# The last batch's turned context is loaded after the first batch's attention output

## The diff under test

One wait more ahead of one load: the turned context of batch 3 waits for the fourth `attend` of batch 0, besides the keys-times-values product of batch 2.

```diff
             def load_ctxT(a):
                 if freed[a]:
                     after(kvs_mm, freed[a])
+                if a == 3:
+                    after(av_mm, GROUPS)
                 load(ctxT_in[a][:, :, 0:P], ctxT[a, :, :, :], ctxT_loaded[a])
```

## The program it belongs to

```python
def _L0_xattn_ref(q, k, v):          # q = layernorm(x), k = v = ctx
    qh, kh, vh = ...                  # 8 heads of 16, 1024 positions
    qh = softmax(qh, axis=3)
    kh = softmax(kh, axis=1)          # over the 1024 positions
    kvs = einsum('bnhd,bnhe->bhde', kh, vh)
    return einsum('bnhd,bhde->bnhe', qh, kvs)

x = x + tanh(g_xattn[0]) * _L0_xattn_ref(layernorm(x), ctx, ctx)
x = x + tanh(g_ffn[0])   * low_rank_experts(layernorm(x))     # top 16 of 64
x = x + tanh(g_xattn[1]) * _L1_xattn_ref(layernorm(x), ctx, ...)   # window of 16
x = x + tanh(g_ffn[1])   * quantized_ffn(layernorm(x))
```

## The kernel as it stood

| | |
|---|---|
| median of 3 runs | 247.77 us (246.39 to 248.06) |
| the profiled execution's own time | 248.29 us |
| its span, slowest core (of 243.2 to 246.5 us) | 246.5 us |
| PE, DVE, ACT, POOL busy | 86%, 60%, 50%, 31% |
| granted clock of TensorE, mean of each core | 0.977 to 0.985 |

### Its profile

One profiled execution on the slowest core, in us unless ns is written; L12 is line 12 of the kernel. 1 busy time (PEld: TensorE's weight loads), 2 busy tenths in 40 slices (PEclk: granted clock), 3 DMA queues, 4 the chain that ended last, 5 costly groups with the idle time before them and its releaser, 6 DMA issues.

```text
span 246.5 us, 8369 instructions; the slowest of 8 cores (243.2 to 246.5 us)
## 1 busy us (share of the span) xinstructions
PE 211.1 (86%) x3738; PEld 145.7 (59%) x3762; DVE 147.7 (60%) x292; ACT 123.3 (50%) x190; POOL 76.2 (31%) x104
## 2 busy tenths in 40 slices
PE   5597797999989939999979999899899998767772
PEld 5247676744387938578547786357697665433330
DVE  0674651450049753238974534817798879399994
ACT  2047141717658504593456762787692433384520
POOL 1000696101103350202363330253603406167005
PEclk9999999999999965999999999999999999999999
DMA  6989981999460300017400000000000100102004
GB/s 144 272 291 287 361 260 40 157 153 178 158 196 4 87 6 3 1 13 279 183 3 5 3 3 0 3 0 3 3 5 7 47 5 5 45 3 85 0 0 170
DMA packets 9299, 21.35 MB, mean 87 GB/s; under 512 B 672, under 2 KB 4896, under 8 KB 8624
## 3 DMA queue, kind: packets, MB, share of 16 engines
q1 hardware_dynamic: 8832, 17.68, 22.4%
q0 software_dynamic: 432, 3.15, 8.0%
HBM read 21.87 MB, written 2.10 MB: 97 GB/s over the span
## 4 chain that ended last, share of the span: by engine, by line
PE 65%; DVE 9%; issue 7%; DMA 6%; POOL 5%; SPq 4%; ACT 3%; DVEq 0%
PE half_a L885 10%; PE half_b L938 10%; PE half_a L902 7%; PE half_b L959 6%; DMA agk<-in_AwT 6%; POOL colsum L392 5%; PE half_a L798 4%; PE half_b L798 4%; SPq L299 4%; PE half_a L938 3%; PE half_b L902 3%; PE half_b L988 3%; DVE am L1420 2%; PE half_a L959 2%; PE half_b L996 2%
## 5 line engine op out<-in xcount | busy, mean ns | idle before, releaser
L938 PE MATMUL half_b<-k_pad,q_exp 64*64 64x32 f32 x768 | 24.8, 220 | 2.1 <-issue 1.3
L938 PEld LDWEIGHTS half_b<-k_pad,q_exp 64*64 64x64 f32 x768 | 23.4, 135 | 4.7 <-issue 4.7
L423 POOL TENSOR_TENSOR probs<-probs,p_rs 128x512 f32<-128x512 f32 x12 | 12.4, 1048 | 38.8 <-DVE p_rs L1378 38.8
L959 PE MATMUL half_b<-pT,v_exp 32*32 32x32 f32 x1536 | 17.9, 199 | 6.1 <-issue 6.0
L959 PEld LDWEIGHTS half_b<-pT,v_exp 32*32 32x32 f32 x1536 | 15.9, 110 | 9.2 <-issue 8.3
L403 POOL TENSOR_SCALAR ve<-ssq 128x1 f32<-128x1 f32 x14 | 3.0, 218 | 50.1 <-ACT passed L555 49.8
L885 PE MATMUL half_a<-agk,norm_own 128*128 128x288 f32 x64 | 18.2, 439 | 0.0
L625 ACT ACTIVATE q_exp<-half_b,q_bias,q_scale 128x512 f32<-128x512 f32 x24 | 16.4, 790 | 2.9 <-PE half_b L798 2.9
L1256 DVE TENSOR_REDUCE k_nmax<-ctx_in 128x1 f32<-128x1024 f32 x4 | 4.9, 1217 | 19.3 <-DMA ctx_in<-in_ctx 19.3
L555 ACT ACTIVATE passed<-rows_x,nm 128x1024 f32<-128x1024 f32 x14 | 16.1, 1147 | 0.4
L885 PEld LDWEIGHTS half_a<-agk,norm_own 128*128 128x128 f32 x64 | 13.0, 208 | 4.2 <-issue 1.0
(11 more groups left out here) (236 smaller groups left out, 474.5 us busy)
## 6 DMA issues: line engine op xcount, KB each, us to landing
row_const<-in_rows SPq DMA_DIRECT2D x1, 2304.0 KB, 13.1
ctx_in<-in_ctx SPq DMA_DIRECT2D x4, 512.0 KB, 6.9
rows_x<-in_x SPq DMA_DIRECT2D x4, 512.0 KB, 13.2
agk<-in_AwT SPq DMA_DIRECT2D x1, 2048.0 KB, 14.8
bw<-in_BwT SPq DMA_DIRECT2D x1, 2048.0 KB, 22.1
out<-rows_x SPq DMA_DIRECT2D x8, 256.0 KB, 2.1
ctxT_own<-in_ctxT SPq DMA_DIRECT2D x3, 512.0 KB, 8.8
norm_own<-in_xT SPq DMA_DIRECT2D x3, 512.0 KB, 6.6
```

Of the source, the lines that this page charges most:

```text
L423: G.tensor_tensor(w, w, scale.unsqueeze(2).broadcast_to([P, TPB, 2 * HD]), ALU.mult).then_inc(w_done, 1)
L938: mm = nc.tensor.matmul(ps[c, i * 2 * HD:(i + 1) * 2 * HD], q_exp[b][c, t, :], k_pad[b % 2][c, t * HD:(t + 2) * HD], start=False, stop=(i ...
L959: mm = nc.tensor.matmul(ps[c, i * 2 * HD:(i + 1) * 2 * HD], v_exp[b][c, t, :], pT[b][c, t, :], start=True, stop=True)
```

## A guess before measuring

The prediction took TensorE, with engine handshakes and not transfers, to bound the stretch where the change acts. No work removed and no later start summed to 0 us on the path: 247.6 us, between 246.0 and 249.2 us.

## Timing with the edit

Run time went down by 0.79%.

| | before | after |
|---|---|---|
| median of 20 runs of each | 247.97 us | 245.78 us |
| ratio after to before, 95% interval | | 0.9921, 0.9897 to 0.9945 |
| the profiled execution's own time | 248.29 us | 244.3 us |
| its spans, eight cores | 243.2 to 246.5 us | 238.4 to 242.5 us |
| granted clock, mean of each core | 0.977 to 0.985 | 0.982 to 0.996 |

The kernel is faster by 0.8%, about 2 us, and the interval leaves no doubt that it is. Two of the 20 executions before and four of the 20 after were slow ones, 3% to 11% longer; the medians hold them, the ratio leaves them out. A difference of 4.0 us between the two profiled spans is more than the medians show; each is one execution.

A forecast was written before the change was run, and what follows sets the result against it.

The forecast's parts named there:

- within 1%: Whole kernel: time after the change stays within 1% of the time before; chance 0.87.
- the sum of 0 us on the path: Path to the kernel's end: the later load and the queue behind it delay nothing, so the change adds 0 us.
- Nobody waits for the late load: Batch 3's turned context: lands by 104.9 us at worst, VectorE first reads it at 128.53 us, slack 23.6 us.
- The loads behind it in SyncE's list do not start later: Last batch's turned x goes out at 108.45 us either way, 15 us after the new wait; row constants follow.
- The stretch is bound by engines and handshakes and not by transfers: 90 to 93.5 us: TensorE sets the pace at granted clock 0.50, DMA share 0.02, so transfers do not bind.
- a few tenths at most: Steps of 82 to 88 us lose a memory neighbour, worth a few tenths; products of 93.5 to 98 us gain it.
- The strongest way to the slower side: New place: transfer shares DMA engines with instruction loading, TensorE stalls 4.6 us, 252.4 us; slower by over 1%: 0.08.

## Review

### Why the prediction missed the gain

The forecast was no change: 247.6 us, with 246.0 to 249.2 as its range and "within 1%" as the likeliest outcome. Measured over 20 runs each, the kernel went from 247.97 to 245.78 us, ratio 0.9921 (0.9897 to 0.9945). The outcome is within 1%, but the gain of 2 us is real, its direction was not forecast, and the median lies 0.2 us under the range. That it is within 1% at all says only that the missed term is small beside 248 us; the sum of 0 us on the path was wrong.

The main cause of the gain: the 512 KB transfer of the turned context no longer runs while TensorE works through the short attention matmuls, where it held up a load of TensorE's instructions; without it that stretch is 1.8 us shorter in the mean of the cores. With such a transfer put back there, into a buffer that nobody reads, the kernel took the time of before again (ratio 1.0004, 0.9956 to 1.0052). With it placed in the later stretch of wide matmuls instead, the gain stayed whole (ratio 0.9922, 0.9883 to 0.9962).

- **Nobody waits for the late load: right.** The load went out at 90.69 us on the slowest core and landed 3.8 us later; its reader ran at 124.21 us.
- **The loads behind it in SyncE's list do not start later: right.** The turned x of the last batch went out at 105.64 us, 15 us after the late load, held by its own wait, as forecast; it was 2.8 us earlier than before, as all behind the attention matmuls was.
- **The stretch is bound by engines and handshakes and not by transfers: wrong, and this is the step that failed.** It was read from a DMA share of 0.02 in 90 to 93.5 us, on a core whose transfer ran from 84.0 to 86.5 us: the window lay behind the transfer and could not show what it did. And a single 16 KB packet every 3.5 us hardly shows in a share, yet TensorE stood still for it. On all eight cores of the kernel before, the packet due during the transfer came 5.2 us after the last instead of 3.5 us (means), and the stretch from the first batch's first attention matmul to the next low-rank product took 14.05 us against 12.23 us with the change. These 1.8 us, most of them the late packet and some 0.2 us a lower clock, are nearly all of the 2 us measured.
- **The early load's place was worth "a few tenths at most": the mis-sized term.** It was priced as a neighbour in the memories, from no row. The engines' own steps kept their durations: the product of queries with keys times values took 2.12 us with the transfer under it, and 2.12 us without. What it cost was 1.8 us, through the instruction loads.
- **The strongest way to the slower side had the right mechanism and the wrong place.** It let the moved transfer collide with instruction loads at its new place, and said that the rows show no such stall at the old one. The trace does show it: on the core that was read TensorE stood for 2.29 us from 86.5 us on, put down to "issue", in the middle of a group of matmuls that waits for nothing, with the transfer just over. The row of the last 60 attention matmuls, read for the forecast, has the next such stop, 1.67 us. At the new place the matmuls are 128 to 512 columns wide, and the next instruction load comes only 12 to 15.5 us after the last (90.6 to 106.1 us on the slowest core). Even two transfers there cost nothing. One more load of 512 KB placed among the score matmuls at about 178 us did cost 0.9% (ratio to the kernel before 1.0012 instead of 0.9921): its instruction load came 5.0 instead of 3.6 us after the last, which shows the same mechanism a second time. On four of the eight cores the granted clock fell to 0.50 right behind that stop, and the stretch took 33.8 us; on the four that kept 1.00 it took 31.9 us, against 30.1 us with the change alone.

The Trainium skill, "Runtime: NRT & Kernel Launch", section "Instruction fetch mechanics", says that an engine's instruction memory is refilled over a DMA queue of its own in blocks of 16 KiB, 256 instructions. The trace agrees: every q8 packet has 16,384 B, there are 29 of them for 7,500 matmuls and weight loads, and the stops lie 256 instructions apart. The same section calls the fetch hidden, because the sequencer dispatches more slowly than the memory fills. Here the measurement differs and decides: 256 short instructions run through in about 1.5 us (60 matmuls in 0.71 and 68 in 0.79 us, with their weight loads under them), a load comes every 3.3 to 4 us, and even after the change TensorE stands still for 0.85 to 1.4 us at the second of the two stops.

A second effect is smaller and not settled. Before, the granted clock falls to 0.50, the 1.2 GHz level, on all eight cores during a stop or within about 1 us of one. After, it stays at 1.00 there on four of the eight. The low-rank products that follow take 12.48 us on those four, and 14.2 to 15.1 us on the other four (13.9 to 15.0 us on all cores before). The slowest core of the profiled execution is one that fell (242.5 us), though one that kept the clock is only 0.2 us shorter. How much the time gains from it is not shown; it can't be much: with two transfers in the late place only one core of eight took 12.48 us, and the gain was the same 0.8%. Whether the shorter stop is what spares the clock was not tried.

What stays open: whether the instruction load waits behind the transfer's packets on its DMA engine or for memory. In the kernel before, the late packet starts within 0.3 us of the end of the transfer's last packet on seven of the eight cores (86.48 and 86.49 us on one), and then takes 1.0 to 1.7 us. With the transfer at its old place cut into four pieces, each issued when the last had landed, the ratio was 0.9926 (0.9887 to 0.9965) and 1.0 of the 1.8 us came back in the stretch. Both fit a wait behind what is queued, but with four pieces two cores of eight still stood for 1.2 to 3.0 us at each stop, and no run tells the queue from the memory.

### What to carry to other kernels

Count an engine's instruction loads among the traffic of a stretch: where TensorE runs many small matmuls, it lives from one 16 KB packet to the next, and a load of 512 KB put there cost about 2 us in this kernel though nobody waited for its data. Move such loads into stretches of wide matmuls, where they cost nothing here, or cut them so that an instruction load meets less. An idle time put down to "issue" in mid-group, at the same matmul in every core, is the sign; look at the DMA view in slices under half a microsecond around it before calling a stretch free of transfers, and look where the transfer runs, not behind it.

### What the runs showed of the hardware

- The instruction loads of TensorE run one at a time in the short-matmul stretch: on core 4 of the changed kernel the packets start at 81.7, 85.2 and 88.6 us, and TensorE takes up work 1.2 to 1.3 us after a packet has landed (1.2 to 1.5 us on all cores before and after). The next load starts about 1.1 us after that. A load that comes late is not made up: on core 4 before, the next ones keep the same 3.5 us.
- The same 512 KB cost 0.8%, nothing, or 0.9% of this kernel's time, by where they run: among attention matmuls, among wide products, among score matmuls.
